# Tail of a mixture-of-experts kernel: three expert tiles instead of two kept on chip, read-back rows weighted on VectorE alone

**Profiler page.** How to read it: one execution, slowest core, us unless ns; L and a number is a source line. 1 busy time by engine, 2 the same in 40 slices (tenths; PEclk the granted TensorE clock), 3 DMA queues, 4 the chain that set the end, 5 groups by cost and what they waited for, 6 DMA issues and landing times.

```text
span 151.3 us, 4051 instructions
## 1 busy us (share of the span) xinstructions
PE 141.4 (93%) x1200; PEld 133.5 (88%) x1200; DVE 102.0 (67%) x307; ACT 77.6 (51%) x210; POOL 89.5 (59%) x116
## 2 busy tenths in 40 slices
PE   5998999799999999997989999999999999999980
PEld 5997888597898999997878999999999999999970
DVE  0528789999987998999769773554643634657243
ACT  3078374775754594860554335535757446345030
POOL 3532943949752587222856597777777777777100
PEclk9999999999999999999999999999999999999999
DMA  4999999400000000327953659787598767701253
GB/s 137 332 325 290 278 139 142 142 4 0 0 2 4 2 0 0 143 71 232 333 146 130 194 151 285 264 262 238 145 308 284 264 201 252 259 25 55 72 224 139
DMA packets 20013, 24.50 MB, mean 162 GB/s; under 512 B 3085, under 2 KB 11625, under 8 KB 19993
## 3 DMA queue, kind: packets, MB, share of 16 engines
q1 hardware_dynamic: 17952, 20.57, 47.0%
q0 software_dynamic: 1440, 2.82, 5.7%
q10 hardware_dynamic: 601, 0.87, 1.6%
HBM read 19.91 MB, written 4.33 MB: 160 GB/s over the span
## 4 chain that ended last, share of the span: by engine, by line
PE 59%; DMA 11%; DVE 9%; POOL 8%; issue 5%; ACT 5%; DVEq 1%; POOLq 0%; ACTq 0%; SPq 0%
PE psum L1444 16%; PE psum L1503 9%; PE psum L1457 8%; POOL y_scratch L627 5%; PE psum L1485 5%; PE psum L1214 3%; DMA g_room<-xf_scratch,idx 3%; PE psum L1216 3%; PE psum L1215 3%; POOL g_room L618 3%; PE psum L1231 2%; DMA ctx_sb<-in_ctx_dram 2%; DMA y_back<-y_scratch 2%; DVE perm L978 2%; DMA slot_gate<-gate_scratch,idx 2%
## 5 line engine op out<-in xcount | busy, mean ns | idle before, releaser
L1444 PE MATMUL psum<-probT,w 128*128 128x128 f32 x368 | 45.5, 276 | 0.5 <-ACT probT L785 0.4
L1444 PEld LDWEIGHTS psum<-probT,w 128*128 128x128 f32 x368 | 43.1, 192 | 0.9 <-ACT probT L785 0.9
L796 ACT ACTIVATE prob<-psum,bias_col 128x128 f32<-128x128 f32 x92 | 26.2, 368 | 32.0 <-PE psum L1444 30.5
L1145 DVE SCALAR_TENSOR_TENSOR probT<-psum,bias_col,prob 128x128 f32<-128x128 f32 x92 | 25.9, 343 | 23.5 <-ACT prob L796 23.4
L618 POOL DMA_INDIRECT g_room<-xf_scratch,idx x22 | 21.8, 990 | 10.5 <-issue 5.6
L552 POOL TENSOR_TENSOR prob<-prob,rowsum 128x1232 f32<-128x1232 f32 x8 | 18.0, 2249 | 11.7 <-DVE rowsum L890 11.7
L1457 PE MATMUL psum<-w,probT 128*128 x184 | 24.6, 277 | 0.1
L1457 PEld LDWEIGHTS psum<-w,probT 128*128 128x128 f32 x184 | 22.4, 191 | 0.3 <-issue 0.2
L1503 PE MATMUL psum<-vo,probT 128*128 128x128 f32 (+1 forms) x160 | 19.3, 276 | 0.0
L627 POOL DMA_INDIRECT y_scratch<-xnT,out_row x16 | 16.2, 1013 | 4.9 <-issue 4.0
L1503 PEld LDWEIGHTS psum<-vo,probT 128*128 128x128 f32 (+1 forms) x160 | 18.5, 192 | 0.0
(11 more groups left out here) (182 smaller groups left out, 205.6 us busy)
## 6 DMA issues: line engine op xcount, KB each, us to landing
w<-in_L_ffn_W_dram SPq DMA_DIRECT2D x54, 256.0 KB, 5.4
early<-in_L_xattn_W_kv_dram SPq DMA_DIRECT2D x2, 512.0 KB, 5.9
y_scratch<-zero_rows SPq DMA_DIRECT2D x2, 512.0 KB, 8.5
x_sb<-in_x_dram SPq DMA_DIRECT2D x2, 256.0 KB, 4.7
early<-in_L_xattn_W_q_dram SPq DMA_DIRECT2D x1, 512.0 KB, 5.8
early<-in_L_xattn_W_out_dram SPq DMA_DIRECT2D x1, 512.0 KB, 8.2
early<-in_L_ffn_b_dram SPq DMA_DIRECT2D x1, 512.0 KB, 4.9
xf_scratch<-xf SPq DMA_DIRECT2D x2, 256.0 KB, 2.2
```

The costliest lines, as they stand in the source:

```text
L796: act.activation(silu[:, j % 2, c, :], psum[:, 2 * (j % 2), c * P:(c + 1) * P], ACT.Silu, bias=bias_col[:, 0, bass.ds(expert, 1), c]).then ...
L1145: dve.scalar_tensor_tensor(out=hT[:, j % 2, c, :], in0=psum[:, 2 * (j % 2) + 1, c * P:(c + 1) * P], scalar=bias_col[:, 1, bass.ds(expert[j ...
L1444: ins = pe.matmul(psum[:, 2 * (j % 2) + a, c * P:(c + 1) * P], w13[:, j % WR, a, c * P:(c + 1) * P], xt[:, j % XR, :], start=True, stop=True)
```

**Old kernel.**

- median of 3 runs: 153.28 us (153.22 to 153.65)
- the profiled execution's own time: 153.07 us
- its span in the trace: 151.3 us
- PE busy: 141.4 us (93%), 1200 matmuls
- DVE (VectorE) busy: 102.0 us (67%)
- ACT (ScalarE) busy: 77.6 us (51%)
- POOL (GpSimd) busy: 89.5 us (59%)
- granted TensorE clock: 1.00, whole span

**Computes.**

```python
logits = x @ Wg + bg
probs = softmax(logits)
top_v, top_i = top_k(probs, 2)                       # 2 of 8 experts for each token
top_v = top_v / (top_v.sum(-1) + 1e-6)
combine = einsum('bsk,bske->bse', top_v, one_hot(top_i, 8))
for e in range(8):
    h = silu(x @ W1[e] + b1[e]) * (x @ W3[e] + b3[e])    # 128 -> 512
    out = out + combine[..., e:e + 1] * (h @ W2[e] + b2[e])
```

**Modification.** DIRECT becomes 3: the last three tiles stay on chip, so there are 20 scatters and three gathers of gates instead of 21 and two, and VectorE builds three token matrices. `own_rows` now goes by halves: the products of all three tiles for the first half of the tokens, then those for the second. The diagonal matrices and their products are gone, and so is ScalarE's weighting. VectorE weights and adds all read-back rows in 16 operations of 128 x 128, k = 0 for both halves and then k = 1 for both, starting from the residual, and then adds each half's PSUM bank. The order of GpSimd's work is otherwise the same: the gate gathers still stand behind the scatter of tile 15.

```diff
--- before.py
+++ after.py
@@ -91,11 +91,10 @@
         vT = early_part(PAIRS * B * M).rearrange("p (a m) -> p a m", a=PAIRS)
         voT = early_part(B * HM).rearrange("p (b n) -> p b n", b=B)
         b2 = early[:, 0:E * P].rearrange("p (e d) -> p e d", e=E)
-        DIRECT = 2
+        DIRECT = 3
         iota_n = early[:, E * P:E * P + N]
         back_to = early[:, E * P + N:E * P + (1 + DIRECT) * N].rearrange("p (j n) -> p j n", j=DIRECT)
-        diag = early[:, E * P + (1 + DIRECT) * N:E * P + (1 + DIRECT) * N + TB * 2 * P].rearrange("p (t k d) -> p t k d", t=TB, k=2)
-        assert E * P + (1 + DIRECT) * N + TB * 2 * P <= 4 * INNER + PAIRS * P
+        assert E * P + (1 + DIRECT) * N <= 4 * INNER + PAIRS * P
 
         VECS = 2
         vec_rows = sb("vec_rows", [VECS, P])
@@ -289,12 +288,10 @@
         gate_st = sem("gate_st")
         slot_gate_ok = [sem(f"slot_gate_ok{n}") for n in range(DIRECT)]
         back_to_ok = sem("back_to_ok")
-        diag_ok = sem("diag_ok")
         own_mm = sem("own_mm")
         back = [[sem(f"back{n}{k}") for k in range(K)] for n in range(B)]
         first_w = sem("first_w")
         second_s = sem("second_s")
-        own_s = sem("own_s")
         o_ok = sem("o_ok")
         o_ok_2 = sem("o_ok_2")
         stored = sem("stored")
@@ -796,12 +793,6 @@
                     act.activation(silu[:, j % 2, c, :], psum[:, 2 * (j % 2), c * P:(c + 1) * P], ACT.Silu,
                                    bias=bias_col[:, 0, bass.ds(expert, 1), c]).then_inc(silu_ok, 1)
 
-            def gate_diagonal(t):
-
-                act.wait_ge(gate_ok, 1)
-                for k in range(K):
-                    act.activation(diag[:, t, k, :], ident[:, :], ACT.Copy, scale=gate_w[:, k, TB + t:TB + t + 1]).then_inc(diag_ok, 1)
-
             expert_xT(0)
             empty_x2T(2)
             act.wait_ge(eid_1_ok, 1)
@@ -818,16 +809,10 @@
                     expert_xT(4)
                 elif 4 <= j < NT - 1:
                     expert_xT(j + 1)
-                if 0 <= j - (FULL + 5) < TB:
-                    gate_diagonal(j - (FULL + 5))
             for n in range(YR):
                 act.wait_ge(y_st[n], 16 * len(range(n, NT - DIRECT, YR)))
             for k in range(K):
                 act.dma_start(y_back[:, k, TB:T, :], rows_of_half(y_dram, k, 1)).then_inc(back[1][k], 16)
-            act.wait_ge(gate_ok, 1)
-            act.wait_ge(back[0][0], 16)
-            for t in range(TB):
-                act.activation(y_back[:, 0, t, :], y_back[:, 0, t, :], ACT.Copy, scale=gate_w[:, 0, t:t + 1]).then_inc(first_w, 1)
             act.wait_ge(o_ok_2, 1)
             act.dma_start(out_rows[:, 1, :, :], xn[:, TB:T, :]).then_inc(stored, 16)
 
@@ -1194,18 +1179,20 @@
                 elif NT - AFTER <= j < NT - AFTER + DIRECT:
                     back_to_tokens(j - NT + AFTER)
 
-            dve.wait_ge(own_mm, 1)
-            dve.tensor_tensor(xn[:, 0:TB, :], x2[:, 0:TB, :], OWN_AT[0].rearrange("p (t d) -> p t d", d=P), ALU.add).then_inc(own_s, 1)
-            dve.wait_ge(back[0][1], 16)
-            for t in range(TB):
-                dve.wait_ge(first_w, t + 1)
-                dve.scalar_tensor_tensor(out=y_back[:, 1, t, :], in0=y_back[:, 1, t, :], scalar=gate_w[:, 1, t:t + 1],
-                                         in1=y_back[:, 0, t, :], op0=ALU.mult, op1=ALU.add).then_inc(second_s, 1)
-            dve.wait_ge(own_s, 1)
-            dve.wait_ge(second_s, TB)
-            dve.tensor_tensor(xn[:, 0:TB, :], xn[:, 0:TB, :], y_back[:, 1, 0:TB, :], ALU.add).then_inc(o_ok, 1)
-            dve.wait_ge(own_mm, 2)
-            dve.tensor_tensor(xn[:, TB:T, :], x2[:, TB:T, :], OWN_AT[1].rearrange("p (t d) -> p t d", d=P), ALU.add).then_inc(o_ok_2, 1)
+            for k in range(K):
+                for half, tiles in enumerate(halves):
+                    dve.wait_ge(back[half][k], 16)
+                    for t in tiles:
+                        if k:
+                            dve.wait_ge(first_w, t + 1)
+                        dve.scalar_tensor_tensor(out=xn[:, t, :], in0=y_back[:, k, t, :], scalar=gate_w[:, k, t:t + 1],
+                                                 in1=xn[:, t, :] if k else x2[:, t, :], op0=ALU.mult,
+                                                 op1=ALU.add).then_inc(second_s if k else first_w, 1)
+            for half, (tiles, done) in enumerate(zip(halves, (o_ok, o_ok_2))):
+                dve.wait_ge(second_s, tiles.stop)
+                dve.wait_ge(own_mm, half + 1)
+                dve.tensor_tensor(xn[:, tiles.start:tiles.stop, :], xn[:, tiles.start:tiles.stop, :],
+                                  OWN_AT[half].rearrange("p (t d) -> p t d", d=P), ALU.add).then_inc(done, 1)
 
         @block.tensor
         def _(pe):
@@ -1462,16 +1449,17 @@
             def own_at(t):
                 return OWN_AT[t // TB][:, t % TB * P:(t % TB + 1) * P]
 
-            def own_rows(n):
-
-                j = NT - DIRECT + n
-                pe.wait_ge(back_to_ok, n + 1)
-                pe.wait_ge(y_ok, j + 1)
-                for t in range(T):
-                    ins = pe.matmul(own_at(t), back_to[:, n, t * P:(t + 1) * P], y_sb[:, j % YR, :], start=(n == 0 and t % TB == 0),
-                                    stop=(n == DIRECT - 1 and t == TB - 1), skip_group_check=True)
-                    if n == DIRECT - 1 and t == TB - 1:
-                        ins.then_inc(own_mm, 1)
+            def own_rows(half):
+
+                for n in range(DIRECT):
+                    j = NT - DIRECT + n
+                    pe.wait_ge(back_to_ok, n + 1)
+                    pe.wait_ge(y_ok, j + 1)
+                    for t in halves[half]:
+                        ins = pe.matmul(own_at(t), back_to[:, n, t * P:(t + 1) * P], y_sb[:, j % YR, :],
+                                        start=(n == 0 and t == halves[half].start), stop=(n == DIRECT - 1 and t == halves[half].stop - 1),
+                                        skip_group_check=True)
+                ins.then_inc(own_mm, 1)
 
             tokens_T(2, open_stage(("xnT", 2))).then_inc(st_mm, 1)
             for i in range(EARLY_VO):
@@ -1570,15 +1558,8 @@
                     expert_xT(j + 1)
                 down(j - 1)
             pe.wait_ge(xt_ok, NT)
-            for n in range(DIRECT):
-                own_rows(n)
-            pe.wait_ge(diag_ok, TB * K)
-            for k in range(K):
-                pe.wait_ge(back[1][k], 16)
-                for t in range(TB, T):
-                    ins = pe.matmul(own_at(t), diag[:, t - TB, k, :], y_back[:, k, t, :], start=False,
-                                    stop=(k == K - 1 and t == T - 1), skip_group_check=True)
-            ins.then_inc(own_mm, 1)
+            for half in range(B):
+                own_rows(half)
 
 
 # ---- launch: one core; inputs and outputs as the reference has them ----
```

**Forecast.** A serial tail was taken as the bound: GpSimd's transfers, last scatter's landing, read-back, weighting, output. Landing stays at 144.9; VectorE's 4.5 us and two 0.65 us additions, plus half delay, give 153.28 + 2.0 = 155.3 us, between 154.5 and 155.9.

**Effect.** Change in run time: +1.1%.

The kernel after took 155.72 us (median of 4 runs, 154.50 to 156.04) against 153.47 us before (153.22 to 154.46). The ratio is 1.0107, 95% interval 1.0065 to 1.0149, or about 1.6 us more (1.0 to 2.3). The medians alone lie 2.25 us apart, still inside that interval. The profiled execution took 155.69 us, its span is 153.9 us.

The account below looks back on a forecast made before the run.

Parts of the forecast that it names:

- The forecast of the weighting: Behind the landing, VectorE does all weighting: 16 operations in 4.5 us, then two additions of about 0.65 us each.
- The 0.15 us added for waits between the groups of k and half: In VectorE's weighting behind the landing: waits between groups raise the 16 operations from about 4.35 to 4.5 us.
- One step of the forecast: In the tail: the removed ScalarE scaling and 2.4 us of diagonal products ran beside VectorE's tail and hardly paid.
- The total forecast of 2.0 us more: Whole kernel: last output transfer starts 1.9 us later, 2.05 with the half delay; 153.28 + 2.0 = 155.3 us.
- The forecast that the third tile saves nothing: GpSimd's queue: a gate gather takes a scatter's 1.28 us slot, so the last scatter still begins at about 139.6.
- the rival under which the kernel would not be slower: Read-back lands 2 us sooner: 1.28 us slot saved, some 0.8 us less landing; 153.2 us; chances faster 0.03, same 0.03.
- The half delay of 0.15 us for the third token matrix: GpSimd's queue: a scatter beside the third token matrix is slowed by perhaps 0.3 us, counted half.
- That TensorE stays off the path: In the tail: TensorE's 24 products last about 5.6 us from 141.0, ending at 146.6, well before VectorE asks.
- A lighter ScalarE in the expert loop: In the expert loop TensorE never idles, so less work on ScalarE gives nothing back.

**Why the prediction was right, and where its terms were off.**

**The main cause.** The kernel is slower because all weighting of the read-back rows now stands on one engine behind the last transfer. From the landing of the first rows to the start of the last output transfer it is 5.5 us after and 3.95 us before. With two tiles kept as before and only the weighting moved to VectorE (with it the products of the kept rows go by halves), that stretch from VectorE's start took 5.52 us, and the kernel 1.0156 times the time of before (1.0110 to 1.0202). With three tiles kept and the old weighting it took 1.0011 times (0.9986 to 1.0036). So the weighting is the loss; a third tile by itself costs or saves nothing beyond that interval.

**Where the 1.6 us come from.** These rows of before show the other two engines at work, and VectorE's last addition:

```profile
144.96 1.28 ACT L830 ACTIVATE y_back<-y_back,gate_w 128x128 f32<-128x128 f32 x4 [5.32 <-DMA y_back<-y_scratch]
...
145.36 2.38 PE L1579 MATMUL psum<-y_back,early 128*128 128x128 f32 x16 [0.61 <-DMA y_back<-y_scratch]
...
148.10 0.68 DVE L1208 TENSOR_TENSOR xn<-x,psum 128x512 f32<-128x512 f32 x1
```

Before, the 16 weightings of 128 x 128 were spread: ScalarE did four in 1.28 us, VectorE four in 1.14 us, and TensorE eight as diagonal products, beside both, ending at 147.74. After the landing VectorE's way was 1.4 us of waiting for ScalarE, 1.25 us of its own four, an addition of 0.60 us, and one of 0.7 us to the last output. After, it is 16 operations in 4.2 us (145.85 to 150.06) and then 1.3 us for both additions. So 4.21 us replaced 2.63 us (144.87 to 147.50). Of the 12 operations that VectorE took over, ScalarE's four cost 1.05 us at this pace and end a wait of 1.4 us, and TensorE's eight add 2.1 us for products that had run beside VectorE. By this estimate from the rows the loss is that of the diagonal products; no run moved the two shares one at a time.

**The forecast of the weighting** was 4.5 us for 16 operations and 1.3 us for the additions, 5.8 us behind the landing. The direction and mechanism held; the size was 0.3 us too high. The operations started 0.26 us apart (4.21 us for 16), close to the 0.27 read from the group of four, and the last one counts to the start of the addition and not to its own end, 0.08 us later. The 0.15 us added for waits between the groups of k and half cost nothing that shows: VectorE was busy without a gap, so the rows of all four transfers had landed by the time that it came to them. One step of the forecast misread the trace of before without touching the sum: it said that ScalarE's scaling ran beside VectorE's tail and hardly paid. VectorE stood waiting for it, from the landing to 146.25, and the end of that wait is what keeps the loss at 1.6 us. The total forecast of 2.0 us more compares with 1.7 us in the traces (spans 153.0 and 151.3 us where the expert loops stand alike), and with ratios of 1.0107 (1.0065 to 1.0149) and 1.0138 (1.0091 to 1.0184) in two measurements of the kernel after, or 1.6 and 2.1 us. That the forecast falls between those is in part luck: the traces place 1.7 us, and executions differ by as much as the rest.

The Trainium skill, in "VectorE: DVE Perf Modes", section "The TRN2 errata", says that an operation with a source in SBUF pays a fixed extra latency, which shows between instructions, and that small tiles pay it each time. The trace agrees in that a quarter of the columns takes more than a quarter of the time: a 128-wide operation follows the last in 0.26 us, while the 512-wide additions are 0.60 us apart (150.14 to 150.73 in the chain), 0.15 us for 128 columns. By these rows alone, the 16 narrow operations pay some 0.11 us each above the rate of the wide one, an estimate of 1.8 us together. The two are not the same operation, and the last additions also read PSUM; before, an addition with both sources in SBUF was followed after 0.60 us too (147.50 to 148.10).

**The forecast that the third tile saves nothing** held. Tile 15 is the last one whose rows are scattered ahead of the gathers of gates. A tile that stays on chip needs the gates of its slots, and GpSimd gathers them. One gather of gates takes the same 1.28 us of GpSimd's queue as one scatter, so the last scatter began 9.48 us behind the scatter of tile 15 before and 9.49 us after. With the third gather left out (the third tile then takes the second tile's gates) it began 8.17 us behind, and the kernel took 1.0030 times the time of before (0.9999 to 1.0061) instead of 1.0107 or 1.0138. That also answers the rival under which the kernel would not be slower, a slot saved and a faster landing: even with the slot saved the trace ended 0.7 us later behind tile 15 than before (19.41 against 18.73 us), since the landing became slower, not faster (3.42 us against 3.13 to 3.16 with the gather and 2.94 before, one trace each).

**The half delay of 0.15 us for the third token matrix** (VectorE builds for each kept tile a matrix that takes its rows back to their tokens) did not come: the distance to the last scatter grew by 0.01 us. The matrix ran from 139.08 to 139.88 us, and the scatter that started at 139.10 took 0.97 us as usual.

**That TensorE stays off the path** held too: its products ended at 147.13 us, 2.9 us before VectorE asked for them. A lighter ScalarE in the expert loop gave nothing back: from GpSimd's first gather behind the routing (at 84.45 us before, 85.15 and 84.38 us in the two traces of after) to TensorE's products with the kept rows it is 56.56 us before (141.01) and 56.46 and 56.61 us after (141.61, 140.99), with TensorE busy for all 30.00 us from 100 to 130 in each.

**What to carry to other kernels.**

Behind the last transfer of this kernel every operation on VectorE counted in full, and work on engines that seem idle over the span had kept that stretch short: count what each engine does between the landing and the output, not its share of the span. Before paying with an extra gather for data that stays on chip, look at what times the queue; here an instruction was exchanged for one of the same 1.28 us. When a change sits in the tail, compare distances from a point ahead of it, since over six traces of the same instructions the point where the tail begins moved by up to 1.07 us.

**What the runs showed of the hardware.**

**A scatter beside a VectorE matrix.** Behind the scatter of tile 15, the two indirect transfers that take longer than 1.00 us (1.18 and 1.27 us) run beside the first and second token matrix, a tensor-scalar operation over 128 x 1024 elements of 0.81 us. The third did not do this. In the timeline of after, the three matrices with the transfers beside them:

```profile
134.73 1.18 POOL L641 DMA_INDIRECT slot_gate<-gate_scratch,idx  x1 [0.30 <-issue]
...
134.98 0.81 DVE L1079 TENSOR_SCALAR early<-early,token_of,slot_gate 128x1024 f32<-128x1024 f32 x1 [2.00 <-DMA slot_gate<-gate_scratch,idx]
...
137.12 0.81 DVE L1079 TENSOR_SCALAR early<-early,token_of,slot_gate 128x1024 f32<-128x1024 f32 x1
...
137.52 1.27 POOL L624 DMA_INDIRECT y_scratch<-xnT,out_row  x1 [0.30 <-DVE xnT L1139]
...
139.08 0.80 DVE L1079 TENSOR_SCALAR early<-early,token_of,slot_gate 128x1024 f32<-128x1024 f32 x1
139.10 0.97 POOL L624 DMA_INDIRECT y_scratch<-xnT,out_row  x1 [0.31 <-issue]
```

The Trainium skill, in "SBUF — State Buffer", section "Who interferes with whom", says that VectorE in a two-port mode and GpSimd contend for a port pair, and that the second to start is blocked for the whole operation of the first. The trace agrees in that a cost appears, and by the start of the next transfer it is 0.2 us with the first matrix (134.73 to 136.22) and 0.3 us with the second (137.52 to 139.10), against 1.28 us otherwise. It does not show a full block in the first case, where the matrix began 0.25 us inside the transfer and took its usual 0.81 us, nor in the third, where both ran at their usual length with 20 ns between their starts. Whether the matrix runs in a two-port mode stands in no row. The measurement decides; what in a transfer is sensitive was not tried.

**The start-up.** The sixteen warm-up transposes at 4 us took 2.44 us in the trace of before, and 3.38, 3.35, 3.39, 3.62 and 2.87 us in the five others, with the same instructions in front of them. Inside them the pace changes: in the trace of before, 4 of these transposes fall into each 0.5 us from 4.5 to 5.5 us and 7 into each from 5.5 to 6.5, while after still has 4 in each from 5.5 to 7.0; the granted clock in these rows is 1.00 in both, so what decides the moment stays open. Tile 15's scatter stood at 130.09 us before and at 130.89, 130.35, 130.86, 131.11 and 130.04 us in the others, not always in step with the transposes. A second spread lies between 76 and 80 us, where GpSimd waits for VectorE's `base`, the experts' first slots: from GpSimd's last gather ahead of that wait to its next addition it is 2.02 to 2.52 us over the six traces.

**The clock in the tail.** With no work for TensorE after 147.13 us, the granted clock falls from 1.00 to 0.74 in the stretch from 150 to 151.5 us and to 0.50, the 1.2 GHz level, behind it; before, where products ran until 147.74 us and the span ended at 151.3, it stayed at 1.00. These are stretches of after: bounds in us, length, then busy us and instructions of PE, PEld, DVE, ACT and POOL, granted clock, DMA share and GB/s.

```profile
142.00:147.00 5.00, 5.00 (x46) 4.94 (x45) 1.36 (x6) 0.00 (x0) 0.00 (x0) 1.00 0.59 215
147.00:150.00 3.00, 0.13 (x2) 0.00 (x0) 3.00 (x12) 0.00 (x0) 0.00 (x0) 1.00 0.00 0
150.00:151.50 1.50, 0.00 (x0) 0.00 (x0) 1.33 (x3) 0.00 (x0) 0.00 (x0) 0.74 0.00 0
151.50:153.90 2.40, 0.00 (x0) 0.00 (x0) 0.00 (x0) 0.00 (x0) 0.00 (x0) 0.50 0.59 219
```

It costs nothing, as no product follows. It does explain why the mean clock is 0.99 after and 1.00 before: that figure is a result of the longer tail, not a reason for the time.
